# The transposed attention scores as four products over 64 rows of the array, in a new order and with a semaphore for each half

## The chip, the cores and the metric

The kernel runs on one core of a Trainium2 chip. The metric is the device time of one execution in microseconds (us); lower is better. All the profile rows below come from one profiled execution on that core.

## What is computed

One transformer layer on 1024 tokens (4 sequences of 256) of width 512. The parts that matter here are the causal attention with 32 heads of width 16, whose keys and values are shared by groups of four heads (8 key heads), and the parts behind it:

```python
q = (x @ Wq + bq).reshape(b, t, h, hd).transpose(0, 2, 1, 3)   # h = 32, hd = 16
k = (x @ Wk + bk).reshape(b, t, kvh, hd).transpose(0, 2, 1, 3) # kvh = 8, each repeated for 4 heads
v = (x @ Wv + bv).reshape(b, t, kvh, hd).transpose(0, 2, 1, 3)
scores = jnp.einsum('bhqd,bhkd->bhqk', q, k) * scale + mask     # causal, t = 256
attn = jax.nn.softmax(scores, axis=-1)
out = jnp.einsum('bhqk,bhkd->bhqd', attn, v)
x = _layernorm(x + out @ Wo + bo)
# then: gate and up products (1376 wide), silu(gate) * up, quantised, down product, quantised
x = _layernorm(x + ffn(x))
```

## The kernel before

The program is written by engine: each engine (TensorE, ScalarE, VectorE, GpSimd, and SyncE for transfers) has its own hand-ordered list of instructions, tied to the others by semaphores. After the projections of queries, keys and values come 32 attention steps. A step `s` is one key head of one sequence, so four query heads by 256 queries by 256 keys. One loop over `i` runs on every engine and works on several steps at once: the plain scores of step `i`, the transposed scores of step `i - 6` (`LAG2`), and the product with the values of step `i - 8` (`LAGV`). Between these, at chosen `i`, stand pieces of the projections of the second half, and later of the output projection. Every four steps are a unit.

What TensorE does in one `i`:

- `scores0` and `scores1`: plain scores (queries on the partitions), of which VectorE takes the negated maximum of each row (tile `neg_max`). In these products keys (`KT`) are multiplied by a stationary operand from `QT`; the rows of the profile name them `bank<-KT,QT`. A product of `later_keys` with an identity adds the causal mask.
- every fourth `i`, `transpose_maxima`: the maxima of a unit are turned (L650), VectorE copies them out as `max_rows` (L1090, L1092), and SyncE stores them by two transfers into spare rows of `QT` (L370). The transposed scores of that unit, two `i` later, wait for them, since with these rows the product already has the maximum subtracted.
- `scores_t`: transposed scores (keys on the partitions), rows `bank<-QT,KT`. The four query heads are two pairs' worth of rows of the array: heads with `a = 0` have their keys in rows 0 to 63 of `KT[:, 0]`, whose rows 64 to 127 are zero, and those with `a = 1` in rows 64 to 127 of `KT[:, 1]`, whose rows 0 to 63 are zero. Two products of 512 columns give the early keys (0 to 127) into banks 3 and 4, two of 256 columns the late keys (128 to 255, for the later queries alone) into the halves of bank 5. All four run over the full 128 rows. ScalarE takes the exponential of each bank (`probabilities`, L872) into `probs`, three instructions a step, and counts them in `exp_done`.
- `pv`: probabilities by values, eight products in fp32 on tiles of the array that are 32 columns wide; four of them, one for each head, write different partitions of bank 6. Rows `bank<-probs,v_ones`, each product as two instructions. The profile prints the form of a product as rows*columns of the array: 128*128, 128*32.

`mm` (L538) issues nearly every product, so the rows of the profile have the line of that helper, and the tiles tell which is which. PEld rows are the loads of the stationary operand, PE rows the products.

Of the kernel before, what the change touches and what calls it, by code (L numbers as in the profile page):

```python
# [14 lines left out]
P = 128  # L15
# [10 lines left out]
def layer(nc, xT, x_tok, w_qkv, b_qkv, w_o, b_o, w_gate_up, w_down, out):  # L26
    D, N = xT.shape
    T = 256
# [10 lines left out]
    HSTEPS = STEPS // 2  # L39
    UNIT = 4  # L40
# [39 lines left out]
    def out_chunk(ch):  # L80

        return ch // 4, Q_ORDER[ch % 4]
# [9 lines left out]
    def at(s):  # L92

        return s // HSTEPS, 2 * Q_ORDER[s % HSTEPS // UNIT] + s // 2 % 2, s % 2

    def pairs_of(s):

        return s % HSTEPS // 2 * 2

    ctx = ExitStack()  # L100
    with ctx:
        def sem(name):
            return ctx.enter_context(nc.semaphore(name))

        bank = [ctx.enter_context(nc.psum_tensor(f"bank{i}", [P, BANK], F32)) for i in range(8)]
# [15 lines left out]
        def tile(name, shape, dt, start):  # L121
            return nc.alloc_sbuf_tensor_at(name, shape, dt, offset=start)
# [41 lines left out]
        KT = [tile("KT", [P, 2, KV, HALF], F32R, r) for r in (r_k0, r_k1)]  # L164
        QT = tile("QT", [P, H // 2, HALF], F32R, r_q)
# [60 lines left out]
        s0_done, s1_done, max0, max1 = sem("s0_done"), sem("s1_done"), sem("max0"), sem("max1")  # L226
        max_t, max_hi, max_lo = sem("max_t"), sem("max_hi"), sem("max_lo")
        max_in = [sem("max_in0"), sem("max_in1")]
        st_done, exp_done, masked, pv_done, o_out = (sem(n) for n in ("st_done", "exp_done", "masked", "pv_done", "o_out"))
        o_in = [[sem(f"o_in{par}{gi}") for gi in range(2)] for par in range(2)]  # L230
        last_in = [sem("last_in0"), sem("last_in1")]
        inverse_out, inverse_in = sem("inverse_out"), sem("inverse_in")
# [25 lines left out]
        def high_part(n):  # L258
            return first_hi[:, n, :] if n < 4 else t_hi[:, n % 2, :]

        def low_part(n):
            return first_lo[:, n, :] if n < 4 else t_lo[:, n % 2, :]
# [15 lines left out]
        W4 = 4 * HD  # L278
# [15 lines left out]
        def stack_queries(engine, n):  # L294

            half, m = STACKED[n]
            pairs = slice(4 * m, 4 * m + 4)
            if half == 0:
                if m == 0:
                    engine.wait_ge(qt_zero_dve, 1)  # L300
                else:
                    engine.wait_ge(qt_zero_pool, 1)
            else:
                engine.wait_ge(st_done, 3 * UNIT * (m + 1))
                engine.dma_start(QT[3:P:32, pairs, :].bitcast(F32), zeros32[:, :]).then_inc(q_in[m], 16)
            for r in range(3):
                if r == 2:
                    engine.wait_ge(chunk_lo, n + 1)
                else:
                    engine.wait_ge(chunk_hi, n + 1)  # L310
                src = low_part(n) if r == 2 else high_part(n)
                engine.dma_start(QT[r:P:4, pairs, :].bitcast(F32), src.bitcast(F32)).then_inc(q_in[m], 16)  # L312

        def weights(engine, t, slot):
            engine.dma_start(gu_raw[:, slot], w_gate_up[t]).then_inc(raw_in[slot], 16)
            engine.dma_start(wd_raw[:, slot], w_down[t]).then_inc(raw_in[slot], 16)

        def down_part(n):

            if n < TT - 1:  # L320
                return n, 0, slice(0, D), ffn_bank[4 + n % 4][:, :]
            half = n - (TT - 1)
            return TT - 1, half, slice(half * D // 2, (half + 1) * D // 2), ffn_bank[(7, 3)[half]][:, 0:D // 2]
# [212 lines left out]
        def _(pe):  # L536
            def mm(out, lhsT, rhs, start, stop, shared=False):
                return nc.tensor.matmul(out, lhsT, rhs, start=start, stop=stop, skip_group_check=shared)  # L538
# [115 lines left out]
            def scores_t(s):  # L654
                half, g, b = at(s)
                pe.wait_ge(max_in[s // UNIT % 2], 32 * (s // UNIT // 2 + 1))
                if s == 0:

                    pe.wait_ge(chunk_lo, UPFRONT - 1)
                    pe.wait_ge(v_in, 1)  # L660
                    pe.wait_ge(v_t, 2)
                q = QT[:, pairs_of(s):pairs_of(s) + 2, b * T:b * T + T]
                for a in range(2):
                    if s:
                        pe.wait_ge(exp_done, 3 * (s - 1) + a + 1)
                    mm(bank[3 + a][:, :], KT[half][:, a, g, b * T:b * T + P], q, True, True, True).then_inc(st_done, 1)
                if s:
                    pe.wait_ge(exp_done, 3 * s)
                for a in range(2):
                    last = mm(bank[5][:, a * T:(a + 1) * T], KT[half][:, a, g, b * T + P:b * T + T], q[:, :, P:T], True, True, True)  # L670
                last.then_inc(st_done, 1)

            def pv(s):
                half, g, b = at(s)
# [138 lines left out]
            for n in range(TT + 1):  # L813
                tt, half, cols, o = down_part(n)
# [3 lines left out]
                for t in range(I_TILES):  # L818
# [3 lines left out]
                    last = mm(o, inter_q[:, t, tok], wdl[:, t, cols], False, t == I_TILES - 1)  # L822
# [3 lines left out]
        def _(act):  # L826
# [33 lines left out]
            def probabilities(e):  # L860
                p = probs[:, e % PROBS]
                for a in range(3):
                    act.wait_ge(st_done, 3 * e + a + 1)
                    if a == 0 and e >= PROBS:
                        act.wait_ge(pv_done, e - PROBS + 1)
                    if a < 2:
                        dst = p[:, 0:3:2, a:REP:2, :].rearrange("p c h q -> p h c q")
                        src = bank[3 + a][:, :].rearrange("p (h c q) -> p h c q", h=2, c=2)
                    else:
                        dst = p[:, 1].rearrange("p (c a) q -> p a c q", a=2)  # L870
                        src = bank[5][:, :].rearrange("p (a c q) -> p a c q", a=2, c=2)
                    nc.scalar.activation(dst, src, ACT.Exp, scale=SCALE).then_inc(exp_done, 1)  # L872

            def copy_o(e):
                group, b = e // 2, e % 2
                act.wait_ge(pv_done, e + 1)
                if b == 0 and group >= 2:
                    ch = group // 2 - 1
                    act.wait_ge(o_in[ch % 2][group % 2], 32 * (ch // 2 + 1))
                nc.scalar.copy(o_cols[:, group % 2, b * T:b * T + T], bank[6][:, 0:T]).then_inc(o_out, 1)  # L880

            def o_hi(ch, cols=slice(0, HALF), count=0):
                half, c = out_chunk(ch)
                act.wait_ge(o_norm, ch + 1 + count)
                if ch == 4:
                    act.wait_ge(st_done, 3 * (HSTEPS + 2 * UNIT))
                nc.scalar.copy(oh[half][:, c, cols], o_raw[:, ch % 2, cols]).then_inc(o_hi_done, 1)

            def load_wo(c):
                act.dma_start(wo_raw[:, c, :], w_o[c * P:(c + 1) * P, :]).then_inc(wo_in[c], 16)  # L890

            def load_x1(k):
                act.dma_start(x1[:, 2 * k:2 * k + 2, :],
                              x_tok[2 * k * P:2 * (k + 1) * P, :].rearrange("(t p) d -> p t d", p=P)).then_inc(x1_in[k], 16)
# [32 lines left out]
            for i in range(STEPS + LAGV):  # L927
                if LAG2 <= i < STEPS + LAG2:
                    probabilities(i - LAG2)
                if i >= LAGV:  # L930
                    copy_o(i - LAGV)
                if i == V_AT - 1:
                    high(K2)
                    high(V2)
                if i in CHUNK_AT:
                    high(CHUNK_AT[i])
                if i in LOAD_WO_AT:
                    act.wait_ge(acc_done, len(SEQ))
                    load_wo(i - LOAD_WO_AT[0])
                if i == 22:  # L940
                    act.wait_ge(st_done, 3 * HSTEPS)
                    act.dma_start(bo_rows[:, :], b_o.partition_broadcast(P)).then_inc(bo_in, 16)
                if i in LOAD_X1_AT:
                    load_x1(LOAD_X1_AT[i])
                if i in WEIGHTS_AT:
                    weights(act, WEIGHTS_AT[i], WEIGHTS_AT[i])
                if i == STEPS + LAG2 - 1:
                    deviation(0, TTH, var_done, std_done)
                for ch in range(2 * C - 1):
                    if i == o_at(ch) + (0 if ch < BOUNCED + 1 else 1):  # L950
                        o_hi(ch)
                if i in WO_AT:
                    act.wait_ge(wo_in[i - WO_AT[0]], 16)
                    nc.scalar.copy(woh[:, i - WO_AT[0], :], wo_raw[:, i - WO_AT[0], :]).then_inc(wo_hi, 1)
                if i in GU_AT:
                    act.wait_ge(raw_in[i - GU_AT[0]], 32)
                    split_gate_up(i - GU_AT[0])
# [47 lines left out]
            for n in range(TT + 1):  # L1005
                tt, half, cols, src = down_part(n)
# [293 lines left out]
```

## Time and profile before

| | |
|---|---|
| time before, median of 3 runs | 330.7 us (330.2 to 331.46) |
| the profiled execution's own time | 332.31 us |
| its span in the trace | 330.6 us |
| TensorE products, busy | 318.2 us (96%) |
| stationary loads, busy | 244.1 us (74%) |
| VectorE, ScalarE, GpSimd, busy | 207.3, 150.0, 133.1 us |

The span is what the trace covers; the execution's own time is 1.7 us longer and holds what lies around it. The profiled execution took 1.6 us more than the median. Busy time of TensorE is no measure of speed by itself: a record of a product holds its way through the array as well as its columns, and records overlap. What a product costs is the distance from its start to the next one's start.

### The profile page before, as it was taken

Reading aid. Unit: us, or ns where it says so; the run is one execution under the profiler, and the core shown is the slowest. Engines: PE = TensorE matmul, PEld = TensorE weight load, DVE = VectorE, ACT = ScalarE, POOL = GpSimd, SP = SyncE. Lnnn points to the kernel's source line nnn. Section 1 sums busy time; section 2 is a strip of 40 time slices with the busy share of each in tenths; the row PEclk is TensorE's granted clock in tenths of the full one; section 3 lists DMA queues with packets and bytes.
Section 4 is the critical chain, followed back from the end, with each engine's and each line's share of the span. In section 5 each row is a group of like instructions: output and inputs, shape, how many; then the busy total and the mean of one; then the engine's idle time right before and its main releaser. Section 6 shows DMA issues by size and latency. Waiting matters only on the chain.

```text
span 330.6 us, 5315 instructions
## 1 busy us (share of the span) xinstructions
PE 318.2 (96%) x1896; PEld 244.1 (74%) x1896; DVE 207.3 (63%) x386; ACT 150.0 (45%) x283; POOL 133.1 (40%) x99
## 2 busy tenths in 40 slices
PE   8999999999999969999999999999999999999991
PEld 4876766667666647777788888888888888888891
DVE  6748794765878853869987353535353535366675
ACT  5841265655776848552354523433233322143232
POOL 9767532322457965985130714431443130000000
PEclk9999999999999999999999999999999999999997
DMA  7499326033375572001031222022201000000111
GB/s 222 141 276 320 108 72 212 28 123 145 107 242 182 165 235 95 32 35 63 0 133 59 95 97 95 7 88 95 95 25 71 1 0 0 2 32 32 65 63 64
DMA packets 19278, 32.44 MB, mean 98 GB/s; under 512 B 4408, under 2 KB 6200, under 8 KB 19256
## 3 DMA queue, kind: packets, MB, share of 16 engines
q1 hardware_dynamic: 15864, 25.34, 23.1%
q10 hardware_dynamic: 3392, 6.82, 6.5%
q8 instruction: 13, 0.21, 0.2%
q14 instruction: 9, 0.07, 0.1%
HBM read 17.04 MB, written 2.18 MB: 58 GB/s over the span
## 4 chain that ended last, share of the span: by engine, by line
PE 86%; DMA 4%; SPq 4%; DVE 2%; ACT 2%; issue 1%; POOL 0%; DVEq 0%; ACTq 0%; POOLq 0%
PE bank L538 85%; SPq L291 2%; DMA QT<-max_rows 2%; DMA QT<-first_lo 2%; SPq L404 1%; PE bank L722 1%; ACT x1T_hi L912 1%; PE bank L650 1%; DVE stats L1249 0%; DVE y L1247 0%; ACT first_hi L854 0%; SPq L312 0%; DVE mag L1195 0%; DVE q_int L1244 0%; ACT sign L1010 0%
## 5 line engine op out<-in xcount | busy, mean ns | idle before, releaser
L538 PE MATMUL bank<-x1T_hi,gate_up_hi 128*128 128x512 f32 x176 | 68.7, 390 | 0.0
L538 PE MATMUL bank<-x1T_hi,gate_up_lo 128*128 128x512 f32 x176 | 68.5, 389 | 0.0
L538 PE MATMUL bank<-x1T_lo,gate_up_hi 128*128 128x512 f32 x176 | 68.5, 389 | 0.0
L872 ACT ACTIVATE probs<-bank 128x512 f32<-128x512 f32 x96 | 50.4, 598 | 28.9 <-PE bank L538 28.9
L474 POOL TENSOR_SCALAR_AFFINE_SELECT probs<-probs 128x1024 f32<-128x1024 f32 x32 | 35.9, 1123 | 45.8 <-ACT probs L872 45.8
L496 POOL TENSOR_TENSOR gate_up_lo<-gate_up_raw,gate_up_hi 128x1024 fp32r<-128x1024 f32 x11 | 27.2, 2475 | 64.6 <-ACT gate_up_hi L899 64.6
L1206 DVE TENSOR_TENSOR val<-silu_g,bank 128x512 f32<-128x512 f32 x22 | 15.1, 687 | 55.5 <-PE bank L538 54.4
L1083 DVE TENSOR_REDUCE neg_max<-bank 128x2 f32<-128x512 f32 x64 | 40.9, 679 | 0.0
L980 ACT ACTIVATE sign<-val 128x512 bf16<-128x512 f32 x22 | 13.9, 632 | 57.9 <-DVE val L1206 57.9
L538 PE MATMUL bank<-KT,QT 128*128 128x512 f32 (+1 forms) x128 | 38.7, 408 | 0.0
L538 PEld LDWEIGHTS bank<-x1T_hi,gate_up_lo 128*128 128x128 f32 x176 | 33.0, 188 | 6.9
L538 PEld LDWEIGHTS bank<-x1T_lo,gate_up_hi 128*128 128x128 f32 x176 | 33.0, 188 | 6.8
L538 PEld LDWEIGHTS bank<-x1T_hi,gate_up_hi 128*128 128x128 f32 x176 | 33.0, 188 | 6.7
L1075 DVE TENSOR_REDUCE neg_max<-bank 128x4 f32<-128x512 f32 x32 | 22.0, 689 | 22.4 <-PE bank L538 22.3
L538 PE MATMUL bank<-w_down_hi,inter_q 128*128 128x512 f32 (+1 forms) x99 | 35.3, 365 | 0.0
L538 PE MATMUL bank<-w_down_lo,inter_q 128*128 128x512 f32 (+1 forms) x99 | 35.2, 365 | 0.0
L538 PE MATMUL bank<-QT,KT 128*128 128x256 f32 (+1 forms) x128 | 29.7, 354 | 2.7 <-DMA QT<-max_rows 2.7
L538 PE MATMUL bank<-later_keys,identity_bf 128*128 128x256 bf16 (+1 forms) x96 | 30.5, 318 | 0.5 <-DMA QT<-first_lo 0.4
L538 PE MATMUL bank<-probs,v_ones 128*32 128x128 f32 (+1 forms) x512 | 27.4, 332 | 0.0
L538 PEld LDWEIGHTS bank<-QT,KT 128*128 128x128 f32 x128 | 22.1, 190 | 6.4 <-DMA QT<-max_rows 2.9
L538 PEld LDWEIGHTS bank<-KT,QT 128*128 128x128 f32 x128 | 22.7, 193 | 1.8 <-DVE neg_max L1083 0.7
L538 PEld LDWEIGHTS bank<-later_keys,identity_bf 128*128 128x128 bf16 x96 | 9.2, 96 | 17.2 <-issue 14.3
(106 smaller groups left out, 515.6 us busy)
## 6 DMA issues: line engine op xcount, KB each, us to landing
gate_up_raw<-w_gate_up SPq DMA_DIRECT2D x9, 512.0 KB, 3.3
QT<-chunk_hi SPq DMA_DIRECT2D x10, 256.0 KB
w_down_raw<-w_down SPq DMA_DIRECT2D x9, 256.0 KB, 3.6
x<-x_tok ACTq DMA_DIRECT2D x4, 512.0 KB, 3.7
out<-y SPq DMA_DIRECT2D x8, 256.0 KB, 2.0
o_raw<-o_cols SPq DMA_DIRECT2D x15, 128.0 KB
wqkv_raw<-w_qkv SPq DMA_DIRECT2D x8, 192.0 KB, 3.5
QT<-chunk_lo SPq DMA_DIRECT2D x5, 256.0 KB
```

Source lines behind the costliest of these rows:

```text
L291: engine.dma_start(KT[half][W4 * a + r:W4 * a + W4:4, a, 4 * gh:4 * gh + 4, :].bitcast(F32), src.bitcast(F32)).then_inc(k_in[gh], 16)
L404: sp.dma_start(x_raw[1][:, c, :], xT[c * P:(c + 1) * P, HALF:N]).then_inc(x2_in[c], 16)
L474: nc.gpsimd.affine_select(out=diagonal, in_=diagonal, compare_op=ALU.is_ge, fill=0.0, base=0, pattern=[[0, 2 * REP], [1, P]], channel_mult ...
L496: nc.gpsimd.tensor_tensor(gul[:, slot], gu_raw[:, slot], guh[:, slot].bitcast(F32), ALU.subtract).then_inc(gu_lo, 1)
L538: return nc.tensor.matmul(out, lhsT, rhs, start=start, stop=stop, skip_group_check=shared)
L650: last = nc.tensor.transpose(bank[7][0:UH, qt * P:(qt + 1) * P], neg_max[:, u % 2, qt, :], identity[:, :])
L722: last = nc.tensor.transpose(x1_bank(tt)[:, c * P:(c + 1) * P], x1[:, tt, c * P:(c + 1) * P], identity[:, :])
L872: nc.scalar.activation(dst, src, ACT.Exp, scale=SCALE).then_inc(exp_done, 1)
L980: nc.scalar.activation(sign[:, k % 2, :], val[:, k % 2, :], ACT.Sign).then_inc(sign_done, 1)
L1075: nc.vector.tensor_reduce(dst, bank[0][:, :].rearrange("p (c a k) -> p c a k", c=2, a=2), AX.X, ALU.max, negate=True).then_inc(max0, 1)
L1083: nc.vector.tensor_reduce(dst, bank[1 + c][:, :].rearrange("p (a k) -> p a k", a=2), AX.X, ALU.max, negate=True).then_inc(max1, 1)
L1206: nc.vector.tensor_tensor(val[:, k % 2, :], silu_g[:, k % 2, :], ffn_bank[2 * k + 1][:, :], ALU.mult).then_inc(val_done, 1)
```

## The change

Each of the four products of `scores_t` runs over the 64 rows that hold keys, in place of 128 with half of them zero. The order becomes early keys of `a = 0`, late keys of `a = 1`, early keys of `a = 1`, late keys of `a = 0`. Neighbours in this order use different rows of the array. Ahead of the last product TensorE waits for the second one's end (`st_late[1]`), as both write bank 5. The single counter `st_done` becomes four semaphores, `st_early[0..1]` and `st_late[0..1]`, and ScalarE and SyncE wait for those. The wait for the exponentials of the step before, which stood as three waits, one ahead of each bank's product, becomes one for all three, ahead of the first product.

```diff
-                q = QT[:, pairs_of(s):pairs_of(s) + 2, b * T:b * T + T]
-                for a in range(2):
-                    if s:
-                        pe.wait_ge(exp_done, 3 * (s - 1) + a + 1)
-                    mm(bank[3 + a][:, :], KT[half][:, a, g, b * T:b * T + P], q, True, True, True).then_inc(st_done, 1)
+                pairs = slice(pairs_of(s), pairs_of(s) + 2)
+                def early_keys(a):
+                    rows = slice(W4 * a, W4 * a + W4)
+                    mm(bank[3 + a][:, :], KT[half][rows, a, g, b * T:b * T + P], QT[rows, pairs, b * T:b * T + T],
+                       True, True, True).then_inc(st_early[a], 1)
+                def late_keys(a):
+                    rows = slice(W4 * a, W4 * a + W4)
+                    mm(bank[5][:, a * T:(a + 1) * T], KT[half][rows, a, g, b * T + P:b * T + T],
+                       QT[rows, pairs, b * T + P:b * T + T], True, True, True).then_inc(st_late[a], 1)
                 if s:
                     pe.wait_ge(exp_done, 3 * s)
-                for a in range(2):
-                    last = mm(bank[5][:, a * T:(a + 1) * T], KT[half][:, a, g, b * T + P:b * T + T], q[:, :, P:T], True, True, True)
-                last.then_inc(st_done, 1)
+                early_keys(0)
+                late_keys(1)
+                early_keys(1)
+                pe.wait_ge(st_late[1], s + 1)
+                late_keys(0)
...
                 for a in range(3):
-                    act.wait_ge(st_done, 3 * e + a + 1)
+                    if a < 2:
+                        act.wait_ge(st_early[a], e + 1)
+                    else:
+                        act.wait_ge(st_late[0], e + 1)
+                        act.wait_ge(st_late[1], e + 1)
...
-                engine.wait_ge(st_done, 3 * UNIT * (m + 1))
+                transposed_scores(engine, UNIT * (m + 1))
...
+        def transposed_scores(engine, steps):
+            for a in range(2):
+                engine.wait_ge(st_early[a], steps)
+                engine.wait_ge(st_late[a], steps)
```

The waits for whole units on ScalarE (two) and SyncE (four) are replaced by `transposed_scores` in the same way.

TensorE's rows in one ordinary step, before: the mask and the second plain score (`KT,QT`), the four transposed products, then the products with the values (`probs,v_ones`).

```order
L538 MATMUL bank<-KT,QT 128x512 [waits max1]
L538 MATMUL bank<-later_keys,identity_bf 128x2x128
L538 MATMUL bank<-QT,KT 128x512 [waits exp_done,max_in1]
L538 MATMUL bank<-QT,KT 128x512 [waits exp_done]
L538 MATMUL bank<-QT,KT 128x256 [waits exp_done]
L538 MATMUL bank<-QT,KT 128x256
L538 MATMUL bank<-probs,v_ones 32x256 [waits o_out,masked]
```

The same place in the changed kernel:

```order
L546 MATMUL bank<-KT,QT 128x512 [waits max1]
L546 MATMUL bank<-later_keys,identity_bf 128x2x128
L546 MATMUL bank<-QT,KT 128x512 [waits exp_done,max_in1]
L546 MATMUL bank<-QT,KT 128x256
L546 MATMUL bank<-QT,KT 128x512
L546 MATMUL bank<-QT,KT 128x256 [waits st_late1]
L546 MATMUL bank<-probs,v_ones 32x256 [waits o_out,masked]
```

A 256-column product has moved between the two of 512 columns, two waits for the exponentials are gone from inside the four, and TensorE now waits inside them for a product of its own (`st_late1`). The sizes printed are those of the output, so the halving of the rows does not show.

ScalarE's rows of one step, before:

```order
L872 ACTIVATE probs<-bank 128x2x2x128 [waits pv_done,st_done]
L872 ACTIVATE probs<-bank 128x2x2x128 [waits st_done] x2
L880 COPY o_cols<-bank 128x256 [waits o_in10,pv_done]
```

And in the changed kernel:

```order
L895 ACTIVATE probs<-bank 128x2x2x128 [waits pv_done,st_early0]
L895 ACTIVATE probs<-bank 128x2x2x128 [waits st_early1]
L895 ACTIVATE probs<-bank 128x2x2x128 [waits st_late1,st_late0]
L903 COPY o_cols<-bank 128x256 [waits o_in00,pv_done]
```

Nothing has moved there; the third exponential waits for two semaphores.

## Rows read from the trace of the kernel before

**Rows 1.** The page: the span in 40 slices, tenths busy.

```profile
PE   8999999999999969999999999999999999999991
...
PEclk9999999999999999999999999999999999999997
```

**Rows 2.** The chain that ended last: start, us, what.

```profile
46.43 13.89 PE bank L538 x120
...
100.00 11.58 PE bank L538 x108
111.58 0.23 PE bank L650 x2
...
112.77 0.56 SPq L370
113.33 0.04 issue
113.37 6.63 DMA QT<-max_rows
120.00 0.04 issue
120.04 4.52 PE bank L538 x47
```

**Rows 3.** Who waited for whom, loads of stationary operands: us, times, longest.

```profile
PEld bank L538 <- DMA QT<-max_rows: 2.9, 1, 2.9
...
PEld bank L538 <- ACT probs L872: 0.2, 1, 0.2
```

**Rows 4.** TensorE's groups by form: busy us, mean ns | idle before.

```profile
L538 PE MATMUL bank<-QT,KT 128*128 128x512 f32 x64 | 22.3, 429 | 2.7 <-DMA QT<-max_rows 2.7
...
L538 PE MATMUL bank<-QT,KT 128*128 128x256 f32 x64 | 12.6, 279 | 0.0
```

**Rows 5.** Timeline 128.5 to 130.8, transposed scores behind output projections: start, us.

```profile
128.46 0.39 PE L538 MATMUL bank<-wo_hi,oT_hi 128*128 128x512 f32 x1
...
129.14 0.85 PE L538 MATMUL bank<-QT,KT 128*128 128x512 f32 x4
129.57 1.58 ACT L872 ACTIVATE probs<-bank 128x512 f32<-128x512 f32 x3 [1.63 <-PE bank L538]
...
129.92 0.86 PE L538 MATMUL bank<-probs,v_ones 128*32 128x256 f32 x16
```

**Rows 6.** Timeline 114.1 to 116.05, an ordinary step.

```profile
114.29 0.28 PE L538 MATMUL bank<-later_keys,identity_bf 128*128 128x256 bf16 x1
114.33 0.94 PE L538 MATMUL bank<-QT,KT 128*128 128x512 f32 x4
115.19 0.86 PE L538 MATMUL bank<-probs,v_ones 128*32 128x256 f32 x16
115.98 0.39 PE L538 MATMUL bank<-later_keys,identity_bf 128*128 128x512 bf16 x1
```

**Rows 7.** Timeline 120.0 to 120.2: the first product behind the long wait.

```profile
120.04 0.51 PE L538 MATMUL bank<-QT,KT 128*128 128x512 f32 x1 [2.72 <-DMA QT<-max_rows]
```

**Rows 8.** Timeline 111.25 to 111.65: the maxima's turn (L650) between products.

```profile
111.30 0.28 PE L538 MATMUL bank<-later_keys,identity_bf 128*128 128x256 bf16 x1
111.42 0.38 PE L650 MATMUL bank<-identity,neg_max 128*16 128x128 f32 x2
111.56 0.49 PE L538 MATMUL bank<-QT,KT 128*128 128x512 f32 x1
```

**Rows 9.** Timeline: exponentials, and the loads of the next step's transposed scores.

```profile
107.41 1.57 ACT L872 ACTIVATE probs<-bank 128x512 f32<-128x512 f32 x3
...
108.52 0.31 PEld L538 LDWEIGHTS bank<-QT,KT 128*128 128x128 f32 x2
...
109.02 0.30 PEld L538 LDWEIGHTS bank<-QT,KT 128*128 128x128 f32 x2 [0.19 <-ACT probs L872]
...
112.08 1.58 ACT L872 ACTIVATE probs<-bank 128x512 f32<-128x512 f32 x3 [0.59 <-PE bank L538]
...
123.35 1.57 ACT L872 ACTIVATE probs<-bank 128x512 f32<-128x512 f32 x3 [0.92 <-PE bank L538]
...
124.61 0.76 PEld L538 LDWEIGHTS bank<-QT,KT 128*128 128x128 f32 x4
```

**Rows 10.** Timeline 42.8 to 46.3: a step with no product with the values behind it.

```profile
43.64 0.94 PE L538 MATMUL bank<-QT,KT 128*128 128x512 f32 x4
44.48 0.38 PE L538 MATMUL bank<-later_keys,identity_bf 128*128 128x512 bf16 x1
```

**Rows 11.** Timeline 104.9 to 106, loads: the step at 105.45.

```profile
105.24 0.10 PEld L538 LDWEIGHTS bank<-later_keys,identity_bf 128*128 128x128 bf16 x1 [0.15 <-issue]
105.45 0.53 PEld L538 LDWEIGHTS bank<-QT,KT 128*128 128x128 f32 x3
```

More of the change, by code:

```diff
@@ L228, in layer @@
         max_in = [sem("max_in0"), sem("max_in1")]
-        st_done, exp_done, masked, pv_done, o_out = (sem(n) for n in ("st_done", "exp_done", "masked", "pv_done", "o_out"))
+        exp_done, masked, pv_done, o_out = (sem(n) for n in ("exp_done", "masked", "pv_done", "o_out"))
+        st_early, st_late = [sem("st_early0"), sem("st_early1")], [sem("st_late0"), sem("st_late1")]
         o_in = [[sem(f"o_in{par}{gi}") for gi in range(2)] for par in range(2)]
@@ L885, in o_hi @@
                 if ch == 4:
-                    act.wait_ge(st_done, 3 * (HSTEPS + 2 * UNIT))
+                    transposed_scores(act, HSTEPS + 2 * UNIT)
                 nc.scalar.copy(oh[half][:, c, cols], o_raw[:, ch % 2, cols]).then_inc(o_hi_done, 1)
@@ L940, in _ @@
                 if i == 22:
-                    act.wait_ge(st_done, 3 * HSTEPS)
+                    transposed_scores(act, HSTEPS)
                     act.dma_start(bo_rows[:, :], b_o.partition_broadcast(P)).then_inc(bo_in, 16)
```

## The prediction

> **What bounds the kernel now.** I read the slices first: TensorE is busy in every one, at nine tenths or more in all but three, and its granted clock is at the full 2.4 GHz but for the last slice [rows 1]. So the clock plays no part, and the question is what TensorE spends its time on. The chain that ended last says the same for the attention steps: from 46.43 us on it is pieces of TensorE alone, one unit of four steps at a time, with one break. There the maxima of a unit are turned at 111.58, and the transfer of `max_rows` lands at 120.00 [rows 2]. The waits name it, 2.9 us, and beside it only 0.2 us for the exponentials [rows 3]. So nearly every nanosecond that a step of `scores_t` gains or loses is paid out in full, 32 times, except ahead of that break, where a slower TensorE only waits less.
>
> **The price of the four products now.** The form table gives 64 products of 512 columns and 64 of 256, two of each per step [rows 4]. Their mean times (429 and 279 ns) are records with stalls and with the way through the array in them; I go by starts. Behind the output projections the loads are hidden: from 128.46 to 129.14 are three products of 512 columns, so 0.227 us each, and from the first transposed product at 129.14 to the first with the values at 129.92 are 0.78 us [rows 5]. Two of 512 columns are 0.454 and two of 256 about 0.227; 0.10 is left over. I take it as the **passage** from products on the whole array to those on tiles of 32 columns. In an ordinary step the same way, from the start of the last mask product to the products with the values, is 115.19 - 114.29 = 0.90 [rows 6].
>
> **The change, part by part.**
>
> *The pairs side by side.* If products on different halves of the rows truly run at once, the streams shrink from 0.68 us to about 0.34. That is the most it can give: 0.34 x 32 = 10.9 us. It is not what the path gets, for three reasons.
>
> *Passage into 64-row tiles.* The trace shows no such tile. The nearest rows speak both ways. The passage to the values costs 0.10 as above. But the maxima's turn is a product of form 128*16 between whole-array ones, and it starts 0.12 behind a 256-column product (0.11 of columns), and the whole-array product behind its two is recorded 0.14 later: no passage to be seen on either side [rows 8]. So it is 0 to 0.10. I take 0.10, as the products with the values, like the new ones, use tiles beside one another. With a passage the first load cannot hide behind the product before. What an open load costs shows behind the long wait: the first record there is 0.51 long and the ordinary one 0.39, so 0.12 [rows 5, 7]. Bounds of the two together: 0 to 0.22. The Trainium skill, TensorEngine Tiling (Array Packing), Key Properties, says that changing the tiling mode drains TensorE. The left-over before the values agrees with it, the maxima's turn does not; by the rule the entry would cost as I have it, and without it nothing.
>
> *TensorE's wait for itself.* The fourth product waits for the end of the second. A 256-column product is 0.28 from start to end [rows 4]. A waiting engine starts 0.04 behind an end: product 129.14, 0.39 long, ScalarE at 129.57 [rows 5]. If the second product starts together with the first, the wait ends 0.32 after that start. Only then is the fourth operand loaded, openly, 0.12. Its columns take 0.11, and then comes the passage to the values, 0.10. The third product (the rows of the second) streams from about 0.11 to 0.34 and is hidden under this.
>
> Sum from the end of the stream before: 0.10 + 0.12 + 0.32 + 0.12 + 0.11 + 0.10 = 0.87. In the ordinary step one adds the mask product's 0.11: 0.98 against 0.90. So **+0.08 a step, 2.6 us for 32**. The halved stream is spent on an entry, two open loads and a wait for a completion.
>
> *Leaving without values.* In the first two steps no product with the values follows; a mask product starts 0.84 behind the first transposed one, with nothing for a passage [rows 10]. There the new tile has to be left too, 0.10 each: +0.2 us.
>
> *The wait for all three exponentials.* In ordinary steps it is free: exponentials from 112.08 end at 113.66, the next step's first transposed load is at 114.29 [rows 6, 9]. That cover, 0.6, shrinks by the 0.2 that the first product comes later, and stays. At two steps there is none. The exponentials that start at 107.41 end at 108.98, while the first load stood at 108.52 and only the late keys waited, to 109.02 [rows 9]: the new wait holds all four, 0.50, of which the old one had cost a few hundredths: +0.45. Those from 123.35 end at 124.92, the load stood at 124.61: 0.35 and 0.1 for the later start: +0.45. Together +0.9 us. ScalarE's third exponential waits for a slightly later product, but comes 1 us behind the first and is covered; the waits of SyncE and ScalarE for whole units come at most 0.2 later in steps that have slack.
>
> *Given back.* At the long wait TensorE is not the bound. The two steps between the turn of the maxima and the wait grow by 0.16 and the wait shrinks as much. At 105.45 the load stands 0.21 behind the mask's in place of directly behind it [rows 11], a smaller wait at the same place in its unit, which takes another 0.16. So -0.3.
>
> **Sum:** 2.6 + 0.2 + 0.9 - 0.3 = +3.4 us. From the profiled execution's own 332.31 that is 335.7; that execution is 1.6 above the median, so from 330.7 I say **334.1 us**, +1.0%.
>
> **The rivals.**
>
> *Faster: no passage into the 64-row tiles.* If the entry is as free as the maxima's turn, the first load hides too, and the way is 0.32 + 0.12 + 0.11 + 0.10 = 0.65 against 0.78: -0.13 a step, -4.2 us. The two stalls stay (+0.8), and the long wait gives back two steps' gain twice (+0.5): -2.9, **327.8 us**. It decides from an entry, passage and load together, below 0.11 in place of 0.22, where the 32 steps outweigh the +0.8 of the rest. For it: rows 8; against it: the 0.10 before the values.
>
> *The ends keep the order of issue.* If the second product's end is told only with the first's, 0.39 from the start in place of 0.28, the wait ends 0.11 later: +0.19 a step, 6.1 + 0.2 + 0.9 - 0.7 = +6.5, **337.2 us**. The trace has no long and short product side by side; those with the values, 16 in one group, do not tell. The Trainium skill, TensorE: Matmul & The Clock Gate, "Part 3: Packing small matmuls", says that matmuls start and end in the order of the program; by that rule this is the case to expect. With a free entry as well, it is -0.02 a step, and with the stalls about +0.3: no change.
>
> *No overlap.* If the four run one behind another (as they would if halves of the rows can't be fed at once), the second starts 0.23 later: 0.87 + 0.23 = 1.10 against 0.78, +0.32 a step, 10.2 + 1.1 - 1.0, **341 us**. Against it: the products with the values do run beside one another. Eight instructions of 256 columns and eight of 128, each an fp32 one, fit in 0.79, from 115.19 to 115.98 [rows 6], which one behind another they couldn't: 3072 columns at 0.227 per 512 are 1.36 us.
>
> **Chances.** The forecast 0.36; ends in order with passage 0.16; no overlap 0.12; free entry (faster) 0.24; free entry with ends in order (same) 0.12. About 0.5%, 1.7 us, is what a measurement of this kernel can tell from no change. So faster 0.24, same 0.12, slower 0.64. The forecast's own range is 333 to 335.5, by the few hundredths in each term. The range over all cases is 327.5 to 338.5: it takes in the free entry and the ordered ends and leaves out no overlap.
>
> **What would show it.** In the changed profile, an ordinary step from the last mask product to the values: about 0.98 us (0.76 if the entry is free, 1.09 with ordered ends, 1.2 with no overlap). Inside it: a gap of 0.2 ahead of the first 64-row load, the second product starting within hundredths of the first, and the fourth load standing 0.32 behind the second product's start. Loads of transposed scores waiting for exponentials: about 1 us in two places, where 0.2 in one stood. The wait for `max_rows` near 2.5. The forecast falls if the step is under 0.88, or if the new wait for exponentials turns up in ordinary steps, where each 0.1 costs 3 us.

## The result and the profile after

The changed kernel takes 334.86 us (median of 4 runs, 334.54 to 336.79), the kernel before 331.08 in the same comparison: a ratio of 1.0117, 95% interval 1.0086 to 1.0148. The forecast was 334.1 us within 327.5 to 338.5. Direction and size came out; not every step on the way did, as shown below. The profiled execution took 335.0 us, its span is 333.1. Ratios and counts leave out two executions in the chip's slow state, one of the kernel before (336.59 us) and one of the full-row variant below (635 us).

The four products in the form table of the changed kernel (busy us, mean ns), to be read beside [rows 4]:

```profile
L546 PE MATMUL bank<-QT,KT 64*128 64x256 f32 x64 | 24.5, 382 | 0.0
L546 PE MATMUL bank<-QT,KT 64*128 64x512 f32 x64 | 19.8, 445 | 0.0
```

The form is now 64*128, so the array is split. A short product's record is 0.10 longer than before (0.28), since in the records of the second and the fourth product stands the open load of their operand. Of the long ones only the first has such a load, and its record was 0.49 before as well [rows 8]. TensorE waits for the transfer of `max_rows` nowhere; what it waits for now, in the loads of stationary operands from 40 to 150 us (us, times, longest), is itself:

```profile
PEld bank L546 <- issue: 17.9, 96, 0.4
PEld bank L546 <- PE bank L546: 9.4, 32, 0.3
PEld bank L658 <- issue: 0.5, 1, 0.5
```

An ordinary step, timeline 117.5 to 119.8, the counterpart of [rows 6]:

```profile
117.58 0.28 PE L546 MATMUL bank<-later_keys,identity_bf 128*128 128x256 bf16 x1
...
117.80 0.30 PEld L546 LDWEIGHTS bank<-QT,KT 64*128 64x128 f32 x3
117.80 0.97 PE L546 MATMUL bank<-QT,KT 64*128 64x512 f32 x4
...
118.33 1.57 ACT L895 ACTIVATE probs<-bank 128x512 f32<-128x512 f32 x3 [1.12 <-PE bank L546]
118.39 0.18 PEld L546 LDWEIGHTS bank<-QT,KT 64*128 64x128 f32 x1 [0.29 <-PE bank L546]
118.70 0.59 PEld L546 LDWEIGHTS bank<-probs,v_ones 128*32 128x32 f32 x16
118.70 0.86 PE L546 MATMUL bank<-probs,v_ones 128*32 128x256 f32 x16
```

From the last mask product to the products with the values it is 118.70 - 117.58 = 1.12 us where it was 0.90. Behind the output projections the same way goes from 130.40 to 131.62, 1.22, where it was 1.01 (the product before now has 512 columns).

```profile
130.40 0.39 PE L546 MATMUL bank<-wo_hi,oT_lo 128*128 128x512 f32 x1
130.72 0.97 PE L546 MATMUL bank<-QT,KT 64*128 64x512 f32 x4
131.62 0.42 PE L546 MATMUL bank<-probs,v_ones 128*32 128x256 f32 x4
```

So the step costs about 0.21 more. Read step by step, and without waits for other engines, 30 of the 32 grow by 0.19 to 0.21, the first by 0.05 and the second by 0.28; together that is 6.5 us, and the kernel lost 3.8. (The expectations below count 32 x 0.21 = 6.7.) Two questions follow: why 0.21 where 0.08 was forecast, and where the rest of the 6.5 went.

That the pairs do run side by side shows in narrow windows. Between 117.79 and 118.00 two of the four have started, and the third by 118.03, 0.23 behind the first: there is no room for 512 columns (0.23) and 256 (0.11) one behind another.

```profile
117.80 0.50 PE L546 MATMUL bank<-QT,KT 64*128 64x512 f32 x2
...
118.03 0.75 PE L546 MATMUL bank<-QT,KT 64*128 64x512 f32 x2
```

The chain of the changed kernel around the place of the old break (start, us, what) runs along TensorE without the 6.63 us of the transfer in [rows 2]. It leaves TensorE at 115.35, by way of ScalarE's copies and transfers of the output, which have no part in the attention's pace:

```profile
102.83 11.86 PE bank L546 x102
114.69 0.22 PE bank L658 x2
114.91 0.44 PE bank L546
...
117.69 5.74 DMA sums<-o_cols
```

### The profile page after: what moved, and what is told of

The parts are those of the page before. It is cut to its first block, busy times and chain, and to the rows that moved or that the text cites. A ratio compares the mean times of both kernels' runs of the same rounds, so it can differ in the third digit from the quotient of the medians.

```text
span 333.1 us, 5344 instructions
## 1 busy us (share of the span) xinstructions
PE 323.3 (97%) x1882; PEld 238.2 (72%) x1896; DVE 208.5 (63%) x386; ACT 150.1 (45%) x283; POOL 133.6 (40%) x99
## 4 chain that ended last, share of the span: by engine, by line
PE 80%; DVE 7%; DMA 7%; ACT 3%; issue 2%; SPq 1%; POOL 0%; ACTq 0%; DVEq 0%
PE bank L546 78%; DMA o_sum<-o_cols 2%; DMA sums<-o_cols 2%; DMA wqkv_raw<-w_qkv 2%; DMA inverse_sums<-sums 1%; DVE o_raw L1140 1%; DVE x L1154 1%; DVE o_sum L1123 1%; ACT probs L895 1%; ACT x1T_hi L935 1%; PE bank L741 1%; DVE o_sum L1130 1%; DVE stats L1272 0%; DVE y L1270 0%; PE bank L658 0%
## 5 line engine op out<-in xcount | busy, mean ns | idle before, releaser
L546 PE MATMUL bank<-QT,KT 64*128 64x512 f32 (+1 forms) x128 | 31.1, 414 | 0.0
L546 PEld LDWEIGHTS bank<-QT,KT 64*128 64x128 f32 x128 | 15.4, 184 | 15.1 <-PE bank L546 9.4
L546 PE MATMUL bank<-later_keys,identity_bf 128*128 128x256 bf16 (+1 forms) x82 | 25.1, 306 | 0.1
L546 PEld LDWEIGHTS bank<-later_keys,identity_bf 128*128 128x128 bf16 x96 | 9.2, 96 | 16.6 <-issue 15.8
```

## The experiments

### The single wait for the exponentials, alone

```diff
 # before.py, scores_t
-                for a in range(2):
-                    if s:
-                        pe.wait_ge(exp_done, 3 * (s - 1) + a + 1)
+                if s:
+                    pe.wait_ge(exp_done, 3 * s)
+                for a in range(2):
                     mm(bank[3 + a][:, :], KT[half][:, a, g, b * T:b * T + P], q, ...)
...
-                if s:
-                    pe.wait_ge(exp_done, 3 * s)
```

> The kernel before, with the three waits for the exponentials made one ahead of the first transposed product, and nothing else. What is disputed is why the changed kernel shows no stall for exponentials at 121 and 126 us, where about 0.45 us each was forecast. Theory A: the stalls belong to the pace of the kernel before, where the exponentials of two steps come late; then this kernel has them, two waits of 0.3 to 0.5 us on exponentials where 0.2 in one stood, and runs 0.5 to 1.0 us longer (+0.15 to +0.3%), less what the wait for max_rows gives back. Theory B: the single wait costs nothing at any pace; no change and no such wait. Ordinary step from the last mask product to the values stays 0.90 us in both.

Ratio 1.0021, interval 0.9989 to 1.0052: not told from no change. Its trace has one of the two forecast stalls. Timeline from 120 to 123, ScalarE and the loads:

```profile
120.75 1.57 ACT L870 ACTIVATE probs<-bank 128x512 f32<-128x512 f32 x3 [0.81 <-PE bank L538]
...
121.89 0.10 PEld L650 LDWEIGHTS bank<-identity,neg_max 128*16 128x16 f32 x2 [0.20 <-issue]
122.44 0.53 PEld L538 LDWEIGHTS bank<-QT,KT 128*128 128x128 f32 x3 [0.45 <-issue]
```

The exponentials end at 122.32 and the loads, which without a stall would stand at 122.00 (0.11 behind the turn's), start at 122.44: 0.44 us, as worked out (0.35 and more). The profile calls it "issue", not a wait for ScalarE; the ends of the rows tell. The other stall, of the step at 108, is not there, as the exponentials ran late there only in the first trace of the kernel before. So in this trace the term is 0.4, not 0.9, and theory A holds for one place of two.

### The short product first

```diff
 # after.py, scores_t
-                early_keys(0)
                 late_keys(1)
+                early_keys(0)
                 early_keys(1)
                 pe.wait_ge(st_late[1], s + 1)
                 late_keys(0)
```

> The changed kernel with the late keys of a=1 (256 columns) issued ahead of the early keys of a=0 (512 columns); all else equal, the fourth product still waits for that 256-column product. Theory A, ends keep the order of issue: the end of the short product was held back to that of the long one ahead of it; issued first it is told at its own end, about 0.11 us sooner, so the fourth load stands about 0.48 behind the first instead of 0.59, the ordinary step falls from 1.12 to about 1.00 us, and the kernel gains 32 x 0.11 = 3.5 us (-1.0% against the changed kernel), unless the wait for max_rows comes back. Theory B, the wait is long because an engine that waits for itself wakes up late, or because the two products don't run side by side: the fourth load stays at 0.59, the time at that of the changed kernel.

332.31 us, ratio 1.0031 (1.0002 to 1.0059) to the kernel before, where the changed kernel has 1.0117. An ordinary step (timeline 114.1 to 116.0; the load row is from the window 114.82 to 114.9):

```profile
114.18 0.28 PE L546 MATMUL bank<-later_keys,identity_bf 128*128 128x256 bf16 x1
...
114.40 0.82 PE L546 MATMUL bank<-QT,KT 64*128 64x256 f32 x4
...
114.94 1.57 ACT L895 ACTIVATE probs<-bank 128x512 f32<-128x512 f32 x3 [0.97 <-PE bank L546]
...
115.15 0.86 PE L546 MATMUL bank<-probs,v_ones 128*32 128x256 f32 x16
```

```profile
114.84 0.18 PEld L546 LDWEIGHTS bank<-QT,KT 64*128 64x128 f32 x1
```

TensorE goes on 0.44 behind the first product instead of 0.59, and the step is 0.97 instead of 1.12. The same 256 columns were waited for, started within the same hundredth as the long product; only the order of issue differs. And the order of the two wake-ups turns with it: in the changed kernel ScalarE woke on the long product at 118.33 and TensorE on the short one at 118.39; here TensorE wakes at 114.84 and ScalarE at 114.94. So the short product's end was held behind the long one's. The semaphores' own events in the traces say it directly. In the changed kernel the short product's comes 0.55 behind the first load, 0.035 behind the long product's, and in this variant 0.40 behind it, ahead of the long product's; TensorE's fourth load follows 0.04 later in both, and all 32 steps agree. So it isn't a late wake-up either. Theory A is shown, and a bit more than its 0.11 came. The time fell by 2.5 us and not by 0.15 x 32 = 4.8, since its trace has the wait for `max_rows` back (1.9), and at 124 the loads stand 0.4 longer, until exponentials end.

### The wait for itself without the tiles

```diff
 # after.py, scores_t
-                    mm(bank[3 + a][:, :], KT[half][rows, a, g, b * T:b * T + P], QT[rows, pairs, ...
+                    mm(bank[3 + a][:, :], KT[half][:, a, g, b * T:b * T + P], QT[:, pairs, ...
 # and in late_keys the same
```

> The changed kernel's order, semaphores and wait for itself, but all four products over the whole 128 rows, so no change of tiling and nothing side by side. It parts the cost of the tiles from that of the wait. Theory A (terms of the sum): no passage and no open load at the entry, products one behind another; second product starts 0.23 behind the first, ends 0.28 later, TensorE goes on 0.09 behind that end (0.60), the open load of 0.11, columns 0.11, passage 0.10: 0.92 from the end of the stream before, in the ordinary step 1.03 to 1.04 us against 0.90 before and 1.12 in the changed kernel. So about 4.3 us over 32 steps above the kernel before less what the wait for max_rows gives back (up to 3 us). Theory B: 64-row products cost nothing extra and the whole loss is the wait: then this one, without the overlap, is slower than the changed kernel, at 1.2 us a step or more.

Ratio 1.0065 (1.0033 to 1.0098). Timeline 115.1 to 116.8, and from narrow windows the second product with the third (115.8 to 115.88) and the fourth load (115.86 to 116.0):

```profile
115.20 0.28 PE L546 MATMUL bank<-later_keys,identity_bf 128*128 128x256 bf16 x1
...
115.24 1.04 PE L546 MATMUL bank<-QT,KT 128*128 128x512 f32 x4
...
116.21 0.86 PE L546 MATMUL bank<-probs,v_ones 128*32 128x256 f32 x16
```

```profile
115.55 0.52 PE L546 MATMUL bank<-QT,KT 128*128 128x256 f32 x2
...
115.89 0.19 PEld L546 LDWEIGHTS bank<-QT,KT 128*128 128x128 f32 x1
```

The step is 1.01: 0.11 over the kernel before, for a wait that no tile shortens or lengthens. The second product starts at 115.55 and is 0.28 long, so it ends at 115.83 and TensorE goes on 0.06 behind that. Theory B (1.2 or more) fails: with whole-array products the wait costs 0.11, half of the changed kernel's 0.22, and the 64-row tiles have a price of their own. The changed kernel is slower than this one, though it streams half as long. On the way to the fourth load the overlap saves only the 0.23 of the first product, as the third is hidden under the wait in both kernels. Against that stand the entry with its open load, 0.22, and the held-back end, 0.15: 0.14 more by this sum, and 1.12 - 1.01 = 0.11 measured.

### Where the rest went: the transfers

In the kernel before, the transfer of `max_rows` is issued 1.4 us behind the bounced sums of the output (`o_sum<-inverse_sums`, 256 KB) in the same queue, beside 1.5 MB of weights in ScalarE's. Four kernels move ScalarE's transfers.

```diff
 # before.py
-    WEIGHTS_AT = {27: 0, 28: 1}
+    WEIGHTS_AT = {24: 0, 26: 1}
```

> The kernel before with the first two weight transfers (768 KB each, ScalarE's queue) issued at i = 24 and 26 instead of 27 and 28. Theory A: the 2.7 us wait for max_rows at 117.3 us is the small transfer standing behind the weights and the bounced sums; with the weights out of its way the wait goes or falls below 1 us and the kernel gains 2 to 3 us (-0.6 to -0.9%). This is what the changed kernel got for nothing by its slower steps. Theory B: the wait depends on the bounced sums (o_sum<-inverse_sums, 256 KB in the same queue, issued 1.4 us ahead of it), not on the weights: the wait stays above 2 us and the time is the same.

0.9988 (0.9958 to 1.0018), no change. The wait moved with the weights, to the unit before; the chain there, with 6.40 us from issue to landing:

```profile
100.71 0.56 SPq L370
101.27 0.04 issue
101.31 6.40 DMA QT<-max_rows
107.71 0.04 issue
107.76 4.46 PE bank L538 x25
```

So the weights are part of what stands in the way; issued beside another unit's maxima they only move the wait.

```diff
 # before.py (first), and after.py (third) with the same lines
-    LOAD_X1_AT = {23: 0, 25: 1, 29: 2, 30: 3}
-    WEIGHTS_AT = {27: 0, 28: 1}
+    LOAD_X1_AT = {23: 0, 25: 1, 26: 2, 27: 3}
+    WEIGHTS_AT = {30: 0, 31: 1}
 # before.py (second)
+    LOAD_X1_AT = {23: 0, 25: 1, 30: 2, 31: 3}
+    WEIGHTS_AT = {26: 0, 27: 1}
```

> The kernel before, with ScalarE's transfers moved again, since the earlier move only moved the wait from one unit's maxima to the one before: the 512 KB loads of x1 that were issued at i = 29 and 30 go to 26 and 27, the weights (768 KB each) from 27 and 28 to 30 and 31. Theory A: what the maxima of i = 28 wait for is the weights; with 512 KB in their place and one step earlier, they land before they are waited for, the wait at 117 us falls below 1 us, and the kernel gains about 2 us (-0.6%). Theory B: they stand behind the bounced sums in their own queue (in five traces the wait ends 8.1 to 9.0 us behind the issue of that transfer whatever the rest); the wait stays at 1.5 us or more and the time is the same.

> The kernel before with the weights issued at i = 26 and 27 and the loads of x1 at 30 and 31, so that nothing of ScalarE's is issued from 28 to 29, while the maxima travel. Theory A (weights in the way): mostly gone, as the second weights have 3 to 5 us to land before the maxima are issued; wait under 1 us, gain about 2 us. Theory B (bounced sums): wait stays at 1.5 us or more. If the weights slow the bounced sums themselves, which are issued at i = 27 beside them, the wait grows.

> The changed kernel with the transfers where the one above has them. It tells whether the give-back at the wait for max_rows is what hid part of the change's loss. Theory A: the loss per step, 0.21 us in the trace or 6.7 us in all, shows in full once neither kernel has that wait: this one at the time of the changed kernel (334 to 335 us, its trace has no such wait to lose) and the kernel before in this form 2 us faster than before, so 6 us (1.8%) between them. Theory B: the give-back is something else, and the difference between the two stays at 3.8 us.

The first: 0.9977 (0.9945 to 1.0009), its trace with 0.5 us of that wait. The second: 0.9956 (0.9924 to 0.9988), faster than the kernel before by that interval; by the medians it is 331.64 against 332.48, 0.9975, so the two forms can't be told apart. Its trace still has 1.7 us of the wait in two places, 1.2 of it here, where theory A had less than 1. But the transfer itself is short. What is late is its issue, behind that of the bounced sums in the same queue, which waits for the landing of the sums' inverses (chain, 109.48 to 118.52):

```profile
109.48 4.33 DMA inverse_sums<-sums
...
113.82 0.62 SPq L399
...
114.54 0.56 SPq L370
115.10 0.04 issue
115.14 3.38 DMA QT<-max_rows
```

The wait of the first fell as theory A has it; the gain of 2 us did not show in the median (330.92 against 332.48 in that comparison, an unclear interval). The changed kernel with the same move: 1.0084 (1.0059 to 1.0109), 334.85 us. Between it and the first I expected 6 us and measured 334.85 - 330.92 = 3.9. Their two traces do lie 6.3 us apart (spans 333.8 and 327.5), but the trace of the first is of the fastest of its 12 executions (329.27), and the other's is 0.7 above its median. So in this form too the kernel before loses time in most executions that its traced one did not lose. The expectation fell. The next four are traces of the unchanged kernels.

> The changed kernel once more, on this chip and beside these. It asks whether its missing wait for max_rows (none in the first trace, 1.7 to 2.9 us of loads waiting in those of the kernel before and of the three variants) belongs to the kernel or to that one execution. Theory A: it belongs to the slower steps, so again no wait above 0.5 us, no stall for exponentials in the steps 20 to 22, and a ratio of 1.010 to 1.014. Theory B: it is chance, and a wait of 1 to 3 us is back in this trace, with a span longer by as much.

> The kernel before, a second trace. Its first trace was of an execution 1.2 us above its median, with 2.9 us of waiting for max_rows; traces of near variants had 1.7 and 1.9. Theory A: the wait is there in every execution and varies (1.5 to 3 us), the steps around it don't; so its time between the transposed scores of steps 19 and 24 is 15.7 to 17.5 us, and 58.9 us from step 1 to step 19. Theory B: some executions have no such wait (14.5 us).

> The kernel before, a third trace, for the spread of the same wait: by theory A again 1.5 to 3 us and 15.7 to 17.5 us from step 19 to step 24.

> The changed kernel, a third trace. Its first two had 0 and 0.7 us of that wait, 15.0 and 15.6 us from step 19 to step 24, and 62.3 us from step 1 to step 19. Theory A: again under 1 us and 15.0 to 15.9 us; then the wait is 1 to 2.5 us shorter in the changed kernel, which is what keeps a loss of 6.7 us in the steps down to about 4. Theory B: 2 us or more.

The changed kernel again: 335.59 us, ratio 1.010 (1.0047 to 1.0154). Loads waiting for `max_rows`: 2.9, 3.2 and 2.4 us in the three traces of the kernel before, and 0, 0.7 and 0 in the three of the changed one (the 0.7 is in the second trace, where at most 0.5 was expected). In these six traces it goes with the kernel, as theory A has it, and so does the time from step 19 to step 24: 17.5, 16.6 and 16.3 us against 15.0, 15.6 and 15.0. Not all of it stands there: in the second trace 0.7 us came earlier, at step 16, so that one takes 59.6 us from step 1 to step 19 where 58.9 was expected. The traces of the kernel before show more than the wait, though. In the second, the products with the values stood 1.0 us for a copy of ScalarE (which waited for the 8 KB transfer of sums, 9.17 us on its way) and the maxima's turn 0.9 for VectorE (products, us, times, longest):

```profile
PE bank L538 <- DMA QT<-max_rows: 2.3, 1, 2.3
PE bank L538 <- ACT o_cols L880: 1.0, 1, 1.0
PE bank L650 <- DVE neg_max L1083: 0.9, 1, 0.9
```

In the third, the clock fell behind the wait. Busy time by stretch (the column behind the engines is the granted clock):

```profile
116.00:118.40 2.40, 0.37 (x3) 0.10 (x1) 1.54 (x3) 0.62 (x1) 0.73 (x2) 1.00 1.05 323
118.40:119.80 1.40, 1.40 (x4) 1.04 (x4) 0.95 (x2) 0.69 (x2) 1.40 (x2) 0.56 0.60 179
119.80:121.30 1.50, 1.50 (x17) 0.60 (x17) 0.35 (x1) 0.89 (x2) 1.50 (x2) 0.50 0.34 124
121.30:122.30 1.00, 1.00 (x8) 0.76 (x4) 0.02 (x1) 0.37 (x1) 0.55 (x1) 0.66 0.53 149
122.30:124.40 2.10, 2.10 (x25) 1.36 (x25) 1.87 (x3) 1.19 (x3) 0.00 (x0) 1.00 0.81 248
```

After about 2 us without work the grant falls to 0.50, the 1.2 GHz level, for about three microseconds, which at half speed loses about 1.5 us more. The traces of the full-row variant and of the early weights have such a stretch too, behind their waits of 2.0 and 2.7 us. In the first trace of the kernel before, the grant stayed full behind the wait of 2.9:

```profile
117.30:120.00 2.70, 0.02 (x1) 0.00 (x0) 2.51 (x4) 0.62 (x1) 1.43 (x2) 1.00 0.93 283
120.00:121.00 1.00, 0.96 (x8) 0.73 (x12) 0.00 (x0) 0.41 (x1) 1.00 (x2) 1.00 0.36 124
```

The changed kernel's three traces have neither the stall behind the copy nor the fall of the clock, and its maxima's turn waits for VectorE 0.2 to 0.4. So what it gets back is the wait (8.5/3 against 0.7/3, 2.6 us less in the mean of the traces) and, in some executions, what follows the wait. The traces add up: from the first load of step 1 to that of step 31 the three of the kernel before take 101.8, 103.5 and 102.3 us, those of the changed one 104.6, 105.2 and 104.4. That is 2.2 more in the mean where the steps grow by 6.3, so about 4 came back; the traced executions' own times are 2.4 apart (means 332.7 and 335.1), where the medians are 3.8 apart.

How often the clock falls, the granted clock of each execution tells. It is 0.992 or less in 28 of 77 executions of the kernel before, and these are 1.5 to 2.2 us longer in the mean than the others beside them. In the 21 executions of the changed kernel (12 of them with the transfers moved) it is never under 0.993. So what goes with the falls is 0.5 to 0.8 us of the kernel before's mean time, at the most.

### The best form of each

```diff
 # after.py with the short product first, and
-    LOAD_X1_AT = {23: 0, 25: 1, 29: 2, 30: 3}
-    WEIGHTS_AT = {27: 0, 28: 1}
+    LOAD_X1_AT = {23: 0, 25: 1, 30: 2, 31: 3}
+    WEIGHTS_AT = {26: 0, 27: 1}
```

> The variant with the short product first, and the transfers where the fastest variant of the kernel before has them (weights at i = 26 and 27, x1 at 30 and 31), as the best form of the changed idea. Its ordinary step is 0.96 us where the kernel before has 0.90. Theory A: the 64-row tiles cost 0.06 us a step, 1.9 us in all, even so, and the transfers give 1 to 1.5 back: within 0.3% of the kernel before, and 0.4 to 0.8% slower than that variant of the kernel before (0.9956). Theory B: with the wait for the long product gone the tiles win and this one is the fastest, below 0.9956.

0.9986 (0.996 to 1.0012), no change against the kernel before, and 0.3% behind the kernel before with the same transfers (0.9956, from another comparison), where theory A had 0.4 to 0.8%. The two intervals overlap, so they don't settle that difference. Nothing supports theory B, by which the tiles make it the fastest.

## Why the prediction was right, and where it was not

The number is right by luck, because errors cancelled. The steps cost 6.5 us where 2.8 was forecast (2.6 and 0.2 for the first two). Against these 3.7 stand the 0.9 of stalls that did not come and a give-back of 2.7 in place of 0.3.

- **TensorE bounds the attention steps, at the full clock; a step's loss is paid in full.** Right in the steps themselves: 30 of the 32 are 0.19 to 0.21 longer, and what lies between them is as long as before but for the waits.
- **Passage into the 64-row tiles 0.10, open load 0.12.** Right: 117.80 is 0.22 behind the mask product, 0.11 of it columns, and the first record is 0.50 long where 0.39 is ordinary. The faster rival, a free entry, is out. The Trainium skill, TensorEngine Tiling (Array Packing), Key Properties, has such a change drain TensorE; here the trace agrees, and in [rows 8] it does not.
- **The pairs side by side.** Right: the third product starts 0.23 behind the first. The rival of no overlap is out.
- **The wait for itself, 0.32 behind the start.** The term that was mis-sized. I had 0.12 + 0.32 = 0.44 from the first load to the fourth, and it measured 118.39 - 117.80 = 0.59. The rival of ordered ends had 0.55 and was given 0.16. The variant with the short product first shows that this rival is the mechanism. The Trainium skill, TensorE: Matmul & The Clock Gate, "Part 3: Packing small matmuls", states it, and these runs agree also for products of unequal length, with 0.55 behind the first load against 0.40. Per step that made +0.21 of +0.08.
- **The fourth product and the passage to the values, 0.33.** 118.70 - 118.39 = 0.31, right.
- **Leaving without values, +0.2.** The second step shows 0.06 of its 0.10: from the first load to the mask product behind the four it is 0.91 where it was 0.85. But TensorE then waits 0.3 less ahead of the next turn of the maxima. The first step grows by 0.05 in all. So this term was not paid.
- **The stalls for exponentials, +0.9.** Wrong for this kernel: none in its traces, since the late exponentials at both places came of late transfers (the one at 108) or of the long wait (the one at 124.6), which it does not have. In the kernel before with the single wait one of them is there, 0.44.
- **Given back, 0.3.** Wrong, and the largest miss beside the wait. I took the landing of `max_rows` as fixed behind its issue, so that a slower TensorE would only shorten the wait by two steps' growth, 0.42 at the measured price. The transfer itself got shorter, as the traces' landing events show: from issue to landing 7.23, 6.86 and 6.55 us in the three traces of the kernel before, 4.03, 5.39 and 4.42 in those of the changed one. With it the knock-on costs went. How far behind the bounced sums it is issued doesn't explain that: 1.4, 2.2 and 2.0 us in the kernel before, 2.6, 2.3 and 2.6 in the changed one, but 2.5 in the full-row variant, where it took 6.53. What goes with it is how far behind it ScalarE issues the weights. Here are the two issues in the first trace of each kernel, before and after:

```profile
112.77 1.13 SPq L370 DMA_DIRECT2D QT<-max_rows  x2
113.37 0.33 ACTq L315 DMA_DIRECT2D gate_up_raw<-w_gate_up  x1
...
115.88 1.14 SPq L378 DMA_DIRECT2D QT<-max_rows  x2
116.67 0.34 ACTq L317 DMA_DIRECT2D gate_up_raw<-w_gate_up  x1
```

  In seven traces the weights are issued 0.6 to 0.7 us behind (three of the kernel before and four variants, the early weights at their earlier unit), and the transfer takes 6.0 to 7.2. In the three of the changed kernel it is 0.8, and it takes 4.0 to 5.4. Where the weights were moved away it takes 4.0 to 4.6. That the slower step gains these 0.1 to 0.2 us of head start, and that they are what frees the transfer, fits all the traces, the variants with steps of 0.97 and 1.01 too, which still wait 1.9 and 2.0 us. But no run moved the weights by 0.2 us alone, so this cause is not shown.

Left open, besides that cause: how the 2.7 us given back in an ordinary execution part between the wait and its followers, of which only the clock could be counted. The medians with the transfers moved (3.9 us apart) don't show the 6.5 us that the steps cost either, and the traces that would tell are of single executions.

## What to carry to other kernels

Splitting the array in two pays only when what the streams save is more than what it costs to go in and out: here 0.34 us of saved columns stood against 0.22 for the entry with its open load and, in the best order, 0.2 for a wait on a product of one's own. Where two products run side by side and one is waited for, issue the one that is waited for first, even if it is the shorter; it saved 0.15 us a step here. And a wait for a transfer elsewhere in the same stretch can hide a loss, here 2.7 of 6.5 us: add up the steps in the trace, not the medians alone, before calling a change nearly neutral.

## What the hardware showed that was not expected

The end of a 256-column product on one half of the rows was told 0.15 us later when a 512-column product on the other half had been issued just ahead of it (0.55 behind the first load against 0.40). A passage from the whole array into 64-row tiles costs 0.10 (117.58 to 117.80, less 0.11 of columns), and about as much is left over ahead of four 32-column tiles beside one another, but nothing is seen at the maxima's turn of form 128*16 [rows 8]. And a stall of 2.9 us in one execution of the kernel before left the clock at its full level, while a shorter one, of about 2 us, in another was followed by about three microseconds at 1.2 GHz. Two transfers of 16 KB took 4.0 us from issue to landing in one trace and 7.2 in another, with 768 KB of weights issued behind them in another queue in both.
